# Dense unused products in a windowed-attention loop, and more of its steps inside the loop

## The diff under test

Each attention step gets four products of 288 columns into an unused part of the V bank, ahead of V and behind its waits. Ten products of 384 columns into bank 6 stand behind the first bias product. TensorE's loop takes in two more steps at its start and two more at its end (steps 6 to 29). For that, the wait of `av` on the semaphore of its bank (`o_lo`, now `o_free`) holds from the first group on, and VectorE credits that semaphore with 4 at the start.

```diff
@@ -191,7 +191,7 @@
         names = ("consts tables late zeroed x0 x1 w_hi split xs_hi xs_lo xv_copied k_hi k_lo q_hi q_lo qx_ready "
                  "qk_done v_done s_done o_done v_hi v_lo sc_ready max_ready shift_ready exp_ready sum_ready rec_ready "
-                 "norm_ready pt_ready pt_hi pt_lo px_ready o_hi o_lo sbias zeros "
+                 "norm_ready pt_ready pt_hi pt_lo px_ready o_hi o_free sbias zeros "
                  "h_done h_ready lstats lmean lveps lrstd lnorm lhi llo t_done t_copied g_done "
                  "mA mB ends_done ends_copied gram_right mp_sum mp_hi y_done y_ready cadd xa_ready xb_ready gate_done gate_ready "
                  "gdiff gmax gahead gshift gcount gsel gtotal grec comb_ready cls_in kept vb_done vb_ready gexp "
@@ -232,7 +232,7 @@
         def attn_steps(stages, loop, body=4):
             depth = max(lag for _, lag in stages)
-            lead = 8
+            lead = 6
             def step(s, u, check):
                 for fn, lag in stages:
@@ -244,7 +244,7 @@
                 return
             for s in range(lead):
                 step(s, s % 4, True)
-            trips = (AB - lead) // body
+            trips = (AB + min(lag for _, lag in stages) - lead) // body
             with loop(0, trips) as i:
                 for u in range(body):
                     step(i * body + (lead + u), u, False)
@@ -626,6 +626,7 @@
         def _(dve):
             for u in range(2):
                 nc.vector.memset(vx[u], 0.0).then_inc(S["zeroed"], 1)
+            nc.vector.memset(pad[:, :], 0.0).then_inc(S["o_free"], 4)
             dve.wait_ge(S["consts"], 16)
             nf = 3 * P + E
@@ -696,7 +697,7 @@
                 dve.wait_ge(S["o_hi"], g * 2 + 2)
                 for ip in range(2):
                     nc.vector.tensor_tensor(o_dst(o_l, g, ip), o_src(u % 2, ip), o_dst(o_h, g, ip),
-                                            ALU.subtract).then_inc(S["o_lo"], 1)
+                                            ALU.subtract).then_inc(S["o_free"], 1)
             def pairs(g, u):
@@ -865,6 +866,9 @@
             nc.tensor.matmul(bank(7)[:, 0:C], bias_v[:, :], w2_f, start=True, stop=True).then_inc(S["vb_done"], 1)
+            for _ in range(10):
+                nc.tensor.matmul(bank(6)[:, 0:3 * P], wq_h, wpk_h[:, 0:3 * P], start=True, stop=True)
+
             def qk(g, u):
                 pe.wait_ge(S["xs_lo"], g + 1)
                 if past(g, 1):
@@ -884,6 +888,8 @@
                 pe.wait_ge(S["xv_copied"], g * 16 + 16)
                 if past(g, 2):
                     pe.wait_ge(S["v_lo"], g - 1)
+                for _ in range(4):
+                    nc.tensor.matmul(ps_v[u % 2][:, NP * 2 * HE:512], wq_h, wpk_h[:, 0:512 - NP * 2 * HE], start=True, stop=True)
                 for n in range(NP):
                     toks = xv[u % 2][:, n * 2 * WIN:(n + 1) * 2 * WIN]
                     for wv in (wv_h, wv_l):
@@ -911,8 +917,7 @@
             def av(g, u):
                 pe.wait_ge(S["px_ready"], g + 1)
                 pe.wait_ge(S["v_lo"], g + 1)
-                if past(g, 2):
-                    pe.wait_ge(S["o_lo"], g * 2 - 2)
+                pe.wait_ge(S["o_free"], g * 2 + 2)
                 hold(6 + u % 2)
                 for n in range(NP):
                     for k in range(4):
@@ -925,7 +930,7 @@
             attn_steps([(qk, 2), (s, 3), (av, 6), (v, 4)], pe.Fori, 2)
-            pe.wait_ge(S["o_lo"], 2 * AB)
+            pe.wait_ge(S["o_free"], 2 * AB + 4)
             pe.wait_ge(S["o_hi"], 2 * AB)
             pe.wait_ge(S["late"], 3 * 16)
             for b in range(B):
```

## The computation

```python
qkv = xt @ w1.T + b1
qkv = jnp.roll(qkv.reshape(b, ht, wd, c, 3), (-ws // 2, -ws // 2), axis=(1, 2))
# ... cut into 4x4 windows and 8 heads: Q, K, V
wei = jnp.einsum('bhijpe,bhijqe->bhijpq', Q, K) / scale
wei = wei + pos_emb[rel[..., 0], rel[..., 1]]      # and the masks of the shift
attn = jax.nn.softmax(wei, axis=-1)
out = jnp.einsum('bhijpq,bhijqe->bhijpe', attn, V)
return out.reshape(b, ht * wd, c) @ w2.T + b2
```

## Where the time went without the edit

| | us |
|---|---|
| median of 3 runs (lowest, highest) | 729.22 (728.85, 729.28) |
| profiled execution | 732.81 |
| its span | 731.0 |
| TensorE busy | 636.0 (87%) |
| VectorE busy | 598.5 (82%) |
| GpSimd busy | 513.2 (70%) |
| ScalarE busy | 504.7 (69%) |

### Its profile

The page is one execution under the profiler, slowest core; times in us unless marked ns, Lnnn a source line. Parts: engine busy times, 40 slices in busy tenths (PEclk is TensorE's granted clock), DMA queues, the critical chain, the costliest instruction groups (busy, mean ns, idle before and its releaser), DMA issues.

```text
span 731.0 us, 40405 instructions
## 1 busy us (share of the span) xinstructions
PE 636.0 (87%) x16428; PEld 489.2 (67%) x16428; DVE 598.5 (82%) x1786; ACT 504.7 (69%) x1132; POOL 513.2 (70%) x694
## 2 busy tenths in 40 slices
PE   3698999999997767755999999999999999999995
PEld 2587887888787756644566666666666666666665
DVE  3564577777975569983999999999999999999994
ACT  3664587888975224541787888788887888878884
POOL 5453476767663236661688888888888888888887
PEclk9999955757665555555999999999999999999998
DMA  6022211211110000000000000000000000000000
GB/s 175 30 65 70 68 38 45 63 38 45 52 31 18 4 1 1 1 0 1 2 10 18 9 7 7 7 14 7 7 7 7 14 7 7 7 14 8 9 9 13
DMA packets 22377, 17.15 MB, mean 23 GB/s; under 512 B 14377, under 2 KB 20010, under 8 KB 22314
## 3 DMA queue, kind: packets, MB, share of 16 engines
q1 hardware_dynamic: 22314, 16.27, 8.5%
HBM read 9.84 MB, written 3.21 MB: 18 GB/s over the span
## 4 chain that ended last, share of the span: by engine, by line
PE 36%; POOL 20%; DVE 18%; issue 17%; ACT 7%; POOLq 1%; DMA 1%; DVEq 0%; SPq 0%; ACTq 0%
PE ps L922 10%; POOL yc L487 10%; PE ps L908 10%; POOL acc L493 8%; DVE ln_n L325 4%; DVE hl L854 4%; PE ps L892 4%; ACT hh L613 2%; DVE smax L301 2%; PE ps L873 2%; POOL xt L335 2%; ACT ye L621 2%; DVE h L734 1%; ACT xa L602 1%; PE ps L875 1%
## 5 line engine op out<-in xcount | busy, mean ns | idle before, releaser
L854 DVE SCALAR_TENSOR_TENSOR hl<-ps,hh 128x512 f16<-128x512 f32 (+1 forms) x400 | 258.8, 666 | 6.2 <-ACT hh L613 2.7
L613 ACT ACTIVATE hh<-ps 128x512 f16<-128x512 f32 (+1 forms) x400 | 233.0, 587 | 37.7 <-PE ps L1046 37.2
L1061 PEld LDWEIGHTS ps<-f_h,hh 128*128 128x128 f16 x1600 | 147.4, 98 | 75.3 <-DVE hl L854 37.9
L1061 PE MATMUL ps<-f_h,hh 128*128 128x64 f16 x1600 | 181.9, 193 | 17.7 <-DVE hl L854 17.6
L1063 PE MATMUL ps<-f_h,hl 128*128 128x64 f16 x1600 | 182.0, 193 | 0.0
L1062 PE MATMUL ps<-f_l,hh 128*128 128x64 f16 x1600 | 182.0, 193 | 0.0
L1062 PEld LDWEIGHTS ps<-f_l,hh 128*128 128x128 f16 x1600 | 143.9, 98 | 20.0
L1045 PE MATMUL ps<-xa,w_h 128*128 128x512 f16 (+1 forms) x400 | 151.2, 378 | 0.0
L487 POOL TENSOR_TENSOR yc<-ye,comb 128x256 f32<-128x256 f32 (+1 forms) x200 | 130.2, 651 | 29.2 <-ACT ye L621 11.4
L1046 PE MATMUL ps<-xb,w_l 128*128 128x512 f16 (+1 forms) x400 | 150.6, 377 | 0.0
L1063 PEld LDWEIGHTS ps<-f_h,hl 128*128 128x128 f16 x1600 | 144.2, 98 | 0.0
(11 more groups left out here) (147 smaller groups left out, 1401.4 us busy)
## 6 DMA issues: line engine op xcount, KB each, us to landing
xf<-in_x SPq DMA_DIRECT2D x24, 224.0 KB, 3.7
xv<-xs SPq DMA_DIRECT2D x28, 112.0 KB, 2.0
out_dram<-acc SPq DMA_DIRECT2D x24, 128.0 KB, 2.0
stage<-in_f SPq DMA_DIRECT2D x12, 128.0 KB, 3.3
xf<-in_x SPq DMA_DIRECT2D x8, 112.0 KB, 2.6
stage<-in_fb SPq DMA_DIRECT2D x4, 128.0 KB, 3.4
late_consts<-in_late SPq DMA_DIRECT2D x1, 357.0 KB
score_tables<-in_tables SPq DMA_DIRECT2D x1, 344.0 KB, 5.7
```

Of the source, the lines that this page charges most:

```text
L613: nc.scalar.activation(hh[e % 2][:, m, 0:n], z_src(e, m, n), ACT.Relu).then_inc(S["h_hi"], 1)
L854: nc.vector.scalar_tensor_tensor(hl[e % 2][:, m, 0:n], z_src(e, m, n), 0.0, hh[e % 2][:, m, 0:n], ALU.max, ALU.subtract).then_inc(S["h_lo" ...
L1061: nc.tensor.matmul(dst, hi, f2_h[:, f * NM + m, :], start=False, stop=False, skip_group_check=True)
```

## Timing with the edit

Run time went up by 0.75%.

| | before, us | changed, us |
|---|---|---|
| median of 20 runs | 730.57 | 740.31 |
| lowest to highest | 727.92 to 735.37 | 729.5 to 755.38 |
| profiled execution | 732.81 | 744.23 |
| its span | 731.0 | 742.4 |

The change makes the kernel a little slower: the ratio is 1.0075, 95% interval 1.0046 to 1.0104. That ratio takes only runs within 1.5% of each kernel's fastest, and the changed kernel scatters so widely that half of its 20, the profiled one among them, lie outside; by the medians of all runs the ratio is 740.31 / 730.57 = 1.0133. The scatter itself is part of the result: 26 us between lowest and highest, against 7 before.

A forecast was written before the change was run, and what follows sets the result against it. TensorE was taken to set the pace in attention. Savings of 12 us (steady steps), 8 (early), 6 (last) and 3 (longer loop), less 3 for the ten products, gave minus 26 us: 703 us, range 688 to 720.

The forecast's parts named there:

- What sets the pace: Attention stage, first 260 us: TensorE is busy 6.52 us of a 7 us step, at a mean granted clock of 0.74.
- The step that failed: Each attention step: a second dense burst beside Q and K was expected to hold the clock up for most of it.
- What a held clock saves: Steady attention step: TensorE gains about 1.0 us (minus 1.45, plus 0.48); ScalarE at 5.9 us lets some 0.7 through.
- the 17 steady steps: Middle of the attention stage: these steps together were to save 12 us.
- The rival that came true: Attention: clock stays, 28 steps pay 0.65 to 0.96 us each plus 3 at the start; near 750 us, chance one in seven.
- The longer loop: TensorE's attention code: unlooped code becomes shorter by two steps at each end, saving 3 us.
- The last steps: End of the attention stage, where the clock is 0.50: 6 us saved, counted apart from the loop's 3.
- The ten products at the start: Ahead of the first Q and K: about 3.2 us at 1.2 GHz, nearly all delay; counted as 3 us lost.
- The early steps: Start of the attention stage, slow and partly waiting for code and data: 8 us saved.

## Looking back

### Why the prediction was wrong

The forecast was 703 us (688 to 720), 26 us faster. The kernel became slower: 740.31 against 730.57 us by the medians.

The main cause is the four unused products in each step. Without them, the ten and the longer loop left in, the kernel took 722.43 us, and 738.87 with them on the same chip: they cost 16.4 us (13.6 without the slowest of the four runs with them). Put alone into the kernel before, they cost 15 (744.73 against 729.78).

*What sets the pace.* That TensorE sets the pace of attention, and that its clock stood at the lower level for about half of a steady step and nearly all of the early and last ones, was read rightly. The Trainium skill, "TensorE: Matmul & The Clock Gate", section "What's actually happening", calls the lower clock the default that activity releases; the trace agrees that the kernel starts on it (448 columns in 0.37 us, 1.2 GHz).

*The step that failed: four dense products hold the clock up for most of a step.* They did not. Between 100 and 200 us the granted clock was 0.70 with them and 0.70 without, in the two profiled executions on one chip. The products changed which parts of a step had the upper clock, not how much of it there was. Of the 16 steps from the 12th Q and K to the last, two were held at the upper level, four were wholly at the lower, and in the other ten Q and K often gained what A·V lost. In 14 of the 16 the products themselves ran at the low clock and took 1.07 us, and a step took 8.44 us on average against 7.29 without them. Runs of low steps occurred as well, five in a row of 10.0 to 10.5 us in the changed kernel's trace from 160.7 to 211.8 us. Eight products in place of four had the clock at 0.86 and took 729.81 us: more of them did hold the clock up longer, but even eight were 7 us slower than none. That density was the means is not borne out either: with one stationary column in place of 128 the same stream of 288 columns took 732.22 us, at a clock of 0.75 in one execution. Its products and V together took 0.13 us less a step than the dense ones and V, by an estimate from single steps about half of its advantage; the rest was not explained.

*What a held clock saves, forecast at 0.7 us a step.* This size was about right, partly by luck. The 16 steps without the four take 7.29 us on average, the two held ones with them 6.90 and 6.35, mean 6.63: 0.66 less. By parts, Q and K fell by 0.72 us (forecast 0.75). Scores and A·V, forecast to fall by 0.7 together, had 0.25 to win in the 14 steps where the clock was up for them anyway and 2.5 in the two wholly low ones, about 0.5 on average (an estimate from 3.99 and 6.2 us against 3.74). The products took 0.60 us instead of 0.48. So TensorE gained nearly 0.7 and not 1.0; the forecast came to 0.7 because it cut its 1.0 for ScalarE. Held throughout, the 17 steady steps would have saved about 11 us by this estimate, 12 were forecast; held in two of 16, these steps lost 18 (135.0 us for these steps against 116.7).

*The rival that came true.* The one named was the clock staying as it is, with every step paying 0.65 to 0.96 us, near 750 us. On average the mechanism is that one. Its price was near (1.07 us at the low clock, 0.60 at the high one), and two things it left out went better: the loop gained 7 to 9 us, and the early steps gained some clock.

*The longer loop, forecast at 3 us.* With the unused products left out, and the loop alone changed, the kernel took 722.40 us against 729.78: 7 us gained; with the ten products left in, 722.43 against 731.66 on another chip, 9 us. TensorE's holes without a releaser behind 200 us fell from 8.5 to 2.9.

*The last steps, forecast at 6 us gained beside the loop.* The 6 us came, but from the loop. From the last Q and K to the start of the last A·V product it is 34.3 us before, 28.0 with the loop alone, 29.3 with loop and ten products, and 28.7 with the four as well, in one execution each.

*The ten products at the start, forecast at a loss of 3 us.* In the chain they take 3.20 us, and the first Q and K start at 11.5 us with them and the loop against 8.4 with the loop alone. By the last Q and K that delay is gone (217.8 and 217.9 us), and in the medians no price can be told (722.43 and 722.40, on two chips).

*The early steps, forecast at 8 us gained.* Here the idea worked in part: in the two executions on one chip the 12th Q and K start at 97.28 us with the four products and at 101.11 without, at a clock of 0.70 against 0.54 between 20 and 100 us. 3.8 us, which the 16 steps behind give back almost five times.

What stays open: what sets whether a given execution holds the clock. The changed kernel ran from 729.5 to 755.38 us over 20 runs, the kernel before from 727.92 to 735.37. The scatter goes with the clock: the mean granted clock of the span was 0.832 in the changed kernel's two fastest runs and 0.795 in its slowest.

### What to carry to other kernels

Work added to keep a clock up is paid in each step, and at the low clock's price wherever the clock does not hold. Before adding it, look step by step at which parts have the upper clock already: here scores and A·V had it in most steps, and only Q and K were left to win much. A dose that is too small can be the worst: here four products paid and did not hold the clock, while none and eight were both faster. And a mean clock hides the pattern: 0.70 with and without the products were steps of quite different length. When several edits come together, time them apart; here 7 to 9 us of gain from the loop were hidden behind some 15 of loss.

### What the runs showed of the hardware

Products of 16 and of 32 columns, each on 64 rows and 64 columns of the array, took the same time as each other at either clock: 112 of them 1.87 us at the upper level and 3.1 at the lower, a ratio of 1.66 rather than 2. Four products of 288 columns took 1.07 us at the lower level and 0.60 at the upper, V's 112 products of 16 columns 1.00 and 0.98, so V hardly answers to the clock. And unused products that fed one column of the array (732.22 us) went with no lower a clock than those that fed 128 (738.87 and 740.31 us).
